# Pre-norm attention and feed-forward block: two rounds with another order of evacuations, and one statistics step behind the copies

**Trace summary.** The page is one execution under the profiler, slowest core; times in us unless marked ns, Lnnn a source line. Parts: engine busy times, 40 slices in busy tenths (PEclk is TensorE's granted clock), DMA queues, the critical chain, the costliest instruction groups (busy, mean ns, idle before and its releaser), DMA issues.

```text
span 1141.8 us, 32975 instructions
## 1 busy us (share of the span) xinstructions
PE 1132.6 (99%) x9553; PEld 933.9 (82%) x9553; DVE 902.4 (79%) x3537; ACT 1017.0 (89%) x3076; POOL 858.9 (75%) x1691
## 2 busy tenths in 40 slices
PE   8999999999999999999999999999999999999998
PEld 7788888888888888888888888888888888877887
DVE  8877787778778778777787777877777787887996
ACT  7988898888989898888989888988899898989997
POOL 5997978778787878788887878788787878784220
PEclk9999999999999999999999999999999999999999
DMA  6200000000000000000000000000000000000111
GB/s 190 57 2 3 2 0 0 0 0 0 0 0 0 0 0 0 0 0 0 0 0 0 0 0 0 0 0 0 0 0 0 0 0 0 1 2 10 38 45 56
DMA packets 13123, 11.58 MB, mean 10 GB/s; under 512 B 673, under 2 KB 10401, under 8 KB 13089
## 3 DMA queue, kind: packets, MB, share of 16 engines
q1 hardware_dynamic: 13088, 11.16, 3.3%
HBM read 6.96 MB, written 4.19 MB: 10 GB/s over the span
## 4 chain that ended last, share of the span: by engine, by line
PE 94%; ACT 3%; DVE 2%; issue 0%; DVEq 0%
PE bank L669 18%; PE bank L636 17%; PE bank L214 15%; PE bank L650 14%; PE bank L215 13%; PE bank L216 13%; ACT work L888 1%; PE bank L646 1%; DVE work L1123 1%; PE bank L677 1%; PE bank L601 1%; PE bank L566 1%; PE bank L701 1%; PE bank L783 0%; ACT k_hi L879 0%
## 5 line engine op out<-in xcount | busy, mean ns | idle before, releaser
L888 ACT ACTIVATE work<-work,row_min 128x192 f32<-128x192 f32 (+1 forms) x1024 | 485.1, 478 | 104.2 <-DVE row_min L1123 103.4
L410 POOL TENSOR_SCALAR work<-work,inv_sum 128x256 f32<-128x256 f32 (+2 forms) x1024 | 439.1, 443 | 134.7 <-DVE inv_sum L1132 132.9
L1123 DVE CUSTOM_DVE_ANT_0 work<-bank,mask 128x192 f32<-128x192 f32 (+1 forms) x512 | 169.5, 387 | 78.1 <-PE bank L636 75.0
L669 PE MATMUL bank<-work,v 128*64 128x256 f32 (+1 forms) x2048 | 222.0, 359 | 0.0
L650 PE MATMUL bank<-ident,work 128*128 128x128 f32 x1536 | 202.5, 272 | 0.0
L888 ACT ACTIVATION_READ_ACCUMULATOR work<-work,row_min 128x1 f32 x1024 | 197.2, 193 | 0.0
L650 PEld LDWEIGHTS bank<-ident,work 128*128 128x128 f32 x1536 | 178.8, 140 | 15.1
L669 PEld LDWEIGHTS bank<-work,v 128*64 128x64 f32 x2048 | 135.7, 136 | 59.8 <-issue 0.7
L420 POOL TENSOR_TENSOR o_lo<-o_f,o_hi 128x512 fp32r<-128x512 f32 x128 | 165.7, 1294 | 10.7
L1123 DVE CUSTOM_DVE_ANT_0 work<-bank,mask_turned 128x192 f32<-128x192 f32 (+1 forms) x512 | 168.6, 386 | 0.0
L636 PE MATMUL bank<-k_hi,q_hi 64*128 64x192 f32 (+1 forms) x1024 | 156.5, 301 | 1.5 <-DVE q_lo L1094 0.7
(11 more groups left out here) (151 smaller groups left out, 2498.2 us busy)
## 6 DMA issues: line engine op xcount, KB each, us to landing
out<-x_all SPq DMA_DIRECT2D x15, 256.0 KB, 2.3
x_all<-in_wgt SPq DMA_DIRECT2D x2, 448.0 KB, 4.9
x_all<-in_wgt SPq DMA_DIRECT2D x2, 256.0 KB, 4.2
late_raw<-in_wot SPq DMA_DIRECT2D x1, 512.0 KB, 6.3
late_raw<-in_fw SPq DMA_DIRECT2D x2, 256.0 KB, 6.8
x_all<-in_x SPq DMA_DIRECT2D x2, 128.0 KB, 2.2
x_all<-in_x SPq DMA_DIRECT2D x1, 256.0 KB, 6.4
out<-x_all SPq DMA_DIRECT2D x2, 128.0 KB, 1.9
```

The costliest lines, as they stand in the source:

```text
L410: last = pool.tensor_scalar(a, a, scale, 1.0, ALU.mult, ALU.mult)
L669: last = pe.matmul(dst, v[:, 2 * b + j, head:head + HEAD_DIM], src, start=j == 0, stop=j == 1)
L888: last = act.activation(a, a, ACT.Exp, bias=row_min[:, s % 4, n:n + 1], scale=-1.0, accum_out=row_sum[:, s % 4, n:n + 1])
L1123: last = dve.tensor_tensor_reduce(out=probs[:, s % 4, PROBS_OFF[hd][i]:PROBS_OFF[hd][i] + KEYS[i]], in0=s_ps[s % 2][hd][:, M_OFF[i]:M_OFF[ ...
```

**Starting point.**

| what | value |
|---|---|
| time, median of 3 runs | 1143.32 us (1143.23 to 1143.61) |
| the profiled execution's own time | 1143.71 us |
| its span in the profile | 1141.8 us |
| PE busy | 1132.6 us (99%) |
| ScalarE (ACT) busy | 1017.0 us (89%) |
| VectorE (DVE) busy | 902.4 us (79%) |
| GpSimd (POOL) busy | 858.9 us (75%) |
| chain that ended last | PE 94%, ACT 3%, DVE 2% |
| granted PE clock | 1.0 |

**Reference program.**

```python
def attn(x, W1, b1, W2, b2, Wg, bg, Wo, bo):
    h = silu(x @ W1.T + b1) @ W2.T + b2
    q, k, v = split(h @ Wg.T + bg, 3)                  # 16 heads of 64
    dots = einsum('bhid,bhjd->bhij', q, k) * 64 ** -0.5
    dots = where(j >= i + 64, -inf, dots)
    out = einsum('bhij,bhjd->bhid', softmax(dots), v)
    return merge_heads(out) @ Wo.T + bo

def ffn(x, w1, b1, w2, b2):                            # 128 -> 512 -> 128
    return gelu(x @ w1 + b1) @ w2 + b2

x = x + attn(layernorm(x), ...)
x = x + ffn(layernorm(x), ...)
```

**Modification.** In two rounds, u = 5 of the first group and u = 6 of the last, ScalarE evacuates keys and queries ahead of the values. On VectorE the second statistics step of the last group (`moments(2, 1, ...)`, u = 6) moves from in front of `k_lo` and `q_lo` to behind the copies of the turned probabilities. GpSimd's and PE's programs stay as they are.

```diff
@@ scalar, unit @@
                 else:
                     exponentials(n * 2, 2 * u)
-                if not (first and u < 2):
+                late_out = first and u == PAIRS - 3 or last and u == PAIRS - 2
+                if not (first and u < 2 or late_out):
                     values_out(n - 2, (u - 2) % PAIRS, first and u == 2)
                 if not (last and u == PAIRS - 1 or first and u < 2):
                     evacuate(("k", *pair_after(it, u)))
                     evacuate(("q", *pair_after(it, u)))
+                if late_out:
+                    values_out(n - 2, (u - 2) % PAIRS, False)
                 if last and u == PAIRS - 1:
                     f_xnt_out(1, 1)
@@ vector, unit @@
                 if u == F_MOMENTS_AT[0] and last:
                     moments(1, 0, f_stats, f_mv)
-                if u == F_MOMENTS_AT[1] and last:
-                    dve.wait_ge(f_xn, 1)
-                    moments(2, 1, f_stats, f_mv)
                 if u == F_NORMAL_AT and last:
                     normal_x(1, 0, f_rstd, f_xn)
@@ vector, unit, behind k_lo and q_lo @@
                         probs_t_out(n * 2 - 2 + b, b)
                         if last and u == PAIRS - 1 and b == 0:
                             f_xnt_out(1, 1)
+                if u == F_MOMENTS_AT[1] and last:
+                    dve.wait_ge(f_xn, 1)
+                    moments(2, 1, f_stats, f_mv)
                 if first and u == 1:
                     reciprocals(n * 2, 2 * u)
```

**Effect.** New time over old: 1.0031, so close to no change.

The changed kernel takes 1147.44 us (median of 7 runs, 1146.1 to 1147.71), the kernel before on the same chip 1143.61 us (median of 7, 1143.23 to 1143.73). The ratio is 1.0031, with a 95% interval of 1.0021 to 1.0040: slower by about 3.8 us, and the interval leaves out a ratio of 1. The runs of the changed kernel lie at two levels: three at 1146.1 to 1146.3 us, four at 1147.4 to 1147.7 us, and none between. The profiled execution is one of the lower level (1146.1 us, span 1144.3 us, against 1141.8 us before). So this trace shows an extra 2.5 us, and the rest has to be looked for elsewhere.

The account below looks back on a forecast made before the run. The prediction took PE to bound the kernel nearly everywhere (busy 99% of the span). It added 2.6 us of delay to 1143.3 us, subtracted 0.05 us gained, and took 1145.8 us, range 1144.9 to 1146.4 us.

Parts of the forecast that it names:

- the main cause: Last group's seventh round: GpSimd waits in order for the later moments, delaying odd normalisation and PE's transposes by 2.6 us.
- The delay reaches the end: Behind the last group's late transposes: PE is full from there on, so nothing gives the 2.6 us back.
- The sum: Whole kernel: 1143.3 + 2.6 - 0.05 = 1145.9 us, taken as 1145.8 because a little may be absorbed.
- The small gain in the first group: First group's sixth round: VectorE's copy comes earlier, but ScalarE's probability copies come later; 0.05 us gained.
- The gain in the last group: Last group's seventh round: VectorE's copies start about 0.57 us earlier, shortening PE's scores wait; waited away at the transposes.
- The strongest way to the other side: GpSimd's hidden slack lets odd normalisation come in time; gains of 0.57 + 0.15 us stay, 1142.6 us; no separate chance.

**Why the prediction had the cause and missed the size.**

The prediction said 1145.8 us, with a range of 1144.9 to 1146.4 us; measured were 1147.44 us, 3.8 us above the kernel before (1143.61 us). The direction and the main cause were right, and the range was too low.

**The main cause: GpSimd waits in order for the moved moments.** In the last group's seventh round the statistics on VectorE moved behind the copies. GpSimd's step on them stands ahead of other work in its program. It began at 1022.50 instead of 1019.98 us, after 2.83 us of idling, although the values that its next piece of work needed were ready at 1019.53 (1018.85 + 0.68). The Trainium skill, page "TensorE: Matmul & The Clock Gate", section "Architectural detail: the array is 16× 32×32, not 1× 128×128", says that GpSimd's queue is strictly first in, first out, for each of its cores; the trace agrees, with those 2.83 us. The odd normalisation came late by as much, and PE took up the eighth round's transposes at 1028.08 instead of 1025.64 us, behind a new wait of 2.77 us. That is 2.44 us, in an execution that had come into the round 0.23 us ahead, so the change costs 2.67 us there; the trace with the moments moved alone gives 2.72 us in the same way (2.48 + 0.24). The prediction had 2.6 us for this delay, and that term was right, though the 1022.63 us that it gave for GpSimd's start is 0.05 us above its own terms (1021.22 + 1.36). With the moments moved alone and ScalarE's order as before the kernel took the same 1147.44 us; with GpSimd's step put behind its odd normalisation it took 1144.49 us.

**The delay reaches the end.** That nothing behind it gives the time back was right. PE's waits from there on are otherwise the same as before, and PE's last transposes in the trace begin 2.48 us later (2.71 us with the 0.23 us of lead). The runs of the lower level, 1146.1 to 1146.3 us, lie 2.5 to 2.6 us above the median of the kernel before.

**The step that failed: the price of the wait was taken as its length alone.** The sum had 2.6 us for the stall and then let PE go on at its old pace; the lowered clock behind it stood at nothing, without a reason. In some executions PE comes out of the stall at half its clock: with the moments moved alone, the trace has a granted clock of 0.50 (1.2 of 2.4 GHz) from 1028 to 1031 us, and the same work took 3.64 instead of 2.23 us. These 1.4 us separate the two levels of the changed kernel's runs, 1146.1 to 1146.3 us (3 of 7, inside the range) and 1147.4 to 1147.7 us (4 of 7). With 20 transposes of no use put into the stall, so that PE stood idle for 0.59 us only, all ten runs took 1145.85 to 1146.48 us. The median fell on the upper level, and so out of the range. A wait of that length on an engine that is busy elsewhere for the whole span deserved a second price in the sum and a range that reached to 1147.8 us.

**The small gain in the first group was not there.** The prediction counted 0.05 us from keys and queries ahead of the output copy. The first sequence's scores behind the sixth round did come 0.15 us earlier. But ScalarE's second probability copy came later, as the prediction had named, and the second sequence's scores lost 0.30 us of their lead (from 0.33 + 0.15 to 0.17 us). Ten microseconds later that was given back: the lead over the kernel before, 0.33 us ahead of anything changed, was 0.31 us at 71.47 us. With this order alone the kernel took 1143.56 us against 1143.42 us, ratio 1.0002 (0.9993 to 1.0012), so neither a gain nor a loss is shown by the times.

**The gain in the last group was waited away**, as predicted. The scores' wait of 0.58 us is gone and they start 0.79 us earlier (1020.35 against 1021.14), of which 0.23 us are that execution's lead and 0.56 us the gain (0.57 had been said). It is the moments' alone: with ScalarE's order left as it was the same scores start at 1020.38. What the prediction did not count in this group is that ScalarE's later second copy takes part of it back: the second sequence's scores start at 1021.46, and at 1021.17 with the old order. Both times PE then stood still for the odd normalisation, so this changes nothing in the time. The strongest way to the other side, slack on GpSimd, did not hold. GpSimd had a pause only where its step already stood: with the step moved behind the odd normalisation PE was 0.25 us ahead at the transposes and lost 1.0 us one round later, most of it in a wait of 0.64 us for GpSimd.

**What to carry to other kernels.**

Before a producer is moved later, look at who waits for it in order and at what stands behind that wait in the same engine's program: here a small step, needed by nobody for microseconds, held the critical engine's input. A side step is cheapest in a pause of its engine; moved out of it, it can cost most of its own length (here 1.0 us on PE for a step of 1.3 us on GpSimd). Where a change makes a busy TensorE stand still for some microseconds, count the lowered clock behind the stall as well as the stall, and look whether the runs lie at one level or at two before taking the profiled one for typical.

**What the runs showed of the hardware.**

An idle time of PE of 2.77 to 3.09 us, in the middle of otherwise dense work, lowered the granted clock in some executions and not in others of the same program: 8 of 13 runs lay at the level 1.4 us higher. That the fall depends on the execution had not been expected. With PE idle for 0.59 us it came in none of ten. One trace of each kind was seen, not one of every run; the runs' mean granted clocks (0.998 to 0.999 at the changed kernel's upper level, 0.999 to 1.000 at its lower) fit to it.

Executions also differ ahead of any change: in six traces the same product of the first group begins between 56.16 and 56.69 us, and one of the last group between 1016.31 and 1016.94 us. So a lead late in a trace is no gain unless it grew where the change acts.
